# Count matrix of a four-layer graph network: the 98 strips written out on three engines, window entries read fourteen at a time

**Trace summary.** The page is one execution under the profiler, slowest core; times in us unless marked ns, Lnnn a source line. Parts: engine busy times, 40 slices in busy tenths (PEclk is TensorE's granted clock), DMA queues, the critical chain, the costliest instruction groups (busy, mean ns, idle before and its releaser), DMA issues. The chain is left out here.

```text
span 2552.5 us, 37847 instructions
## 1 busy us (share of the span) xinstructions
PE 2030.5 (80%) x7917; PEld 809.5 (32%) x7918; DVE 1694.7 (66%) x3433; ACT 771.7 (30%) x1532; POOL 796.3 (31%) x854
## 2 busy tenths in 40 slices
PE   4888877759979977877778787877762979998998
PEld 2333333324446511211111121211111445544454
DVE  6877776748865579998888898888981432331112
ACT  1012222220101155555555455555540111220000
POOL 3000000000000047777777777777773000000000
PEclk8999999979979955555555555555566999998999
DMA  2222222231122211111111111111113232221110
GB/s 84 80 78 75 76 72 74 73 85 50 54 80 66 55 15 16 19 18 20 17 20 16 20 19 18 20 17 20 17 21 86 78 105 76 70 83 32 60 27 25
DMA packets 198286, 123.51 MB, mean 48 GB/s; under 512 B 33689, under 2 KB 197659, under 8 KB 198249
## 3 DMA queue, kind: packets, MB, share of 16 engines
q1 hardware_dynamic: 164770, 106.66, 14.4%
q0 software_dynamic: 25600, 13.16, 3.9%
q10 hardware_dynamic: 7878, 3.22, 0.5%
HBM read 92.81 MB, written 30.14 MB: 48 GB/s over the span
## 5 line engine op out<-in xcount | busy, mean ns | idle before, releaser
L1339 POOL DMA_INDIRECT g_parts<-heads,at_rowno x768 | 734.6, 957 | 248.9 <-issue 245.3
L808 PE MATMUL g_agg<-g_AT,g_parts 128*128 (+1 forms) x2625 | 528.2, 362 | 40.9 <-PEq L873 31.7
L1395 PE MATMUL at_s_ps<-at_none,at_identb 128*128 128x448 bf16 x700 | 374.1, 534 | 218.3 <-ACT g_parts L1432 130.2
L1396 PE MATMUL at_s_ps<-at_ajp,at_pick 12*128 12x448 bf16 x700 | 372.4, 532 | 0.0
L808 PEld LDWEIGHTS g_agg<-g_AT,g_parts 128*128 128x128 bf16 x2625 | 260.5, 100 | 300.0 <-issue 40.1
L439 PE MATMUL bd_cnt_ps<-bd_hot_hd,bd_hot_lo 128*128 128x512 bf16 x542 | 206.6, 389 | 96.8 <-DVE bd_hot_hd L411 61.9
L411 DVE TENSOR_SCALAR bd_hot_hd<-bd_codes,bd_shifts,gi_places 128x800 bf16<-128x800 int16 x542 | 261.3, 482 | 0.0
L1432 ACT COPY at_S<-at_s_ps 128x448 f32<-128x448 f32 x350 | 181.6, 532 | 165.6 <-PE at_s_ps L1396 118.1
L410 DVE TENSOR_SCALAR bd_hot_lo<-bd_low,gi_lows 128x128 bf16<-128x128 int16 x542 | 136.3, 251 | 134.3 <-issue 89.0
L1395 PEld LDWEIGHTS at_s_ps<-at_none,at_identb 128*128 128x128 bf16 x700 | 73.6, 105 | 468.5 <-ACT g_parts L1432 229.8
L1432 ACT COPY g_parts<-at_s_ps 128x448 f32<-128x448 f32 x350 | 181.0, 531 | 130.2 <-PE at_s_ps L1396 122.1
(11 more groups left out here) (353 smaller groups left out, 2075.2 us busy)
## 6 DMA issues: line engine op xcount, KB each, us to landing
bd_ring<-in_edge_attr SPq DMA_DIRECT2D x271, 128.0 KB, 2.2
g_parts<-heads,at_rowno POOLq DMA_INDIRECT x800, 2.4
g_parts<-ptab SPq DMA_DIRECT2D x12, 672.0 KB, 5.9
ptab<-g_stage SPq DMA_DIRECT2D x14, 336.0 KB, 2.9
c_inv<-inv SPq DMA_DIRECT2D x14, 224.0 KB, 3.2
c_xT<-xT SPq DMA_DIRECT2D x14, 224.0 KB, 2.7
g_meT<-meT SPq DMA_DIRECT2D x14, 224.0 KB, 2.6
g_ind<-ind SPq DMA_DIRECT2D x14, 224.0 KB, 4.6
```

What stands on the lines that cost most here:

```text
L808: ins = nc.tensor.matmul(out, d["parts"][:, k, part, :], d["AT"][:, k, bass.ds(c * CH, CH)], start=(k == 0 and part == 0), stop=(k == KB - ...
L1339: nc.gpsimd.indirect_dma_start(G[:, k, :], None, heads, bass.IndirectOffsetOnAxis(ap=rowno[:, k:k + 1], axis=0)).then_inc(q[f"gath{half}"] ...
L1395: nc.tensor.matmul(s_ps[n % SIDES][:, 0:CH], identb[:], none[:, cols], start=True, stop=False)
L1396: nc.tensor.matmul(s_ps[n % SIDES][:, 0:CH], pick[:, h, :], ajp[:, cols], start=False, stop=True).then_inc(q["smm"], 1)
```

**Old kernel.**

- median of the runs: 2547.24 us
- time of the profiled execution: 2554.16 us
- its span: 2552.5 us
- TensorE, VectorE, ScalarE, GpSimd busy: 80%, 66%, 30%, 31%
- first and last start of `hot_lo` (L410), 542 in all: 43.1 and 535.1 us
- `hot_lo`, mean: 251 ns
- `hot_hd`, mean: 482 ns
- mean granted TensorE clock over the span: 0.78

**Reference program.**

```python
src = randint(50000, 0, 3125)
dst = (3125 * uniform(50000) ** 2).astype(int32)      # sorted
s   = segment_sum(x[src], dst, 3125)                  # = counts @ x
deg = segment_sum(ones, dst, 3125)
a   = segment_sum(edge_attr_128, dst, 3125)           # used by the third layer
```

**Modification.** The loop over windows is replaced by straight-line code on VectorE, TensorE and ScalarE: 98 copies of the window's body, with the window number a constant, and seven reads of fourteen table entries each. SyncE keeps a loop, now of seven rounds with fourteen bodies each, and reads fourteen entries at the head of a round. The inner loops over visits stay as they are on all engines.

```diff
--- before.py
+++ after.py
@@ -24,6 +24,7 @@
 D = 128
 WIN = 32
 NWIN = -(-N // WIN)
+ATONCE = 14
 NPAD = NWIN * WIN
 KB = -(-N // P)
 ROWS = KB * P
@@ -296,17 +297,28 @@
         return bounded(self.nc, self.eng.snap(self.reg), self.most)
 
 
-def windows(m, eng, wins, body):
+def windows(m, eng, wins, body, count=2):
 
 
     nc = m.nc
     lo, end = Held(m, eng, "lo", NT - 2 * GT), Held(m, eng, "end", NT)
-    with eng.Fori(0, NWIN, 2) as w0:
-        entries = window_entries(nc, eng, wins, bounded(nc, eng.snap(w0), NWIN - 2), 2)
-        for u, entry in enumerate(entries):
+    with eng.Fori(0, NWIN, count) as w0:
+        entries = window_entries(nc, eng, wins, bounded(nc, eng.snap(w0), NWIN - count), count)
+        for j, entry in enumerate(entries):
             lo.set(entry & 511)
             end.set(entry >> 9)
-            body(bounded(nc, eng.snap(w0 + u), NWIN - 1), u, lo.value, end.value)
+            body(bounded(nc, eng.snap(w0 + j), NWIN - 1), j % 2, lo.value, end.value)
+
+
+def every_window(m, eng, wins, body):
+
+
+    lo, end = Held(m, eng, "lo", NT - 2 * GT), Held(m, eng, "end", NT)
+    for first in range(0, NWIN, ATONCE):
+        for j, entry in enumerate(window_entries(m.nc, eng, wins, first, ATONCE)):
+            lo.set(entry & 511)
+            end.set(entry >> 9)
+            body(first + j, (first + j) % 2, lo.value, end.value)
 
 
 def window_entries(nc, eng, wins, first, count):
@@ -389,7 +401,7 @@
                     n.add(1)
                     due.add(8)
 
-            windows(m, sp, d["wins"], body)
+            windows(m, sp, d["wins"], body, ATONCE)
             sp.wait_ge(arrived[1], (n.value >> 1) * 16 + 8)
             sp.wait_ge(arrived[0], ((n.value + 1) >> 1) * 16)
             sp.sem_inc(attrs, 2)
@@ -416,7 +428,7 @@
                                             ALU.is_equal).then_inc(dots, 1)
                     n.add(1)
 
-            windows(m, dve, d["wins"], body)
+            every_window(m, dve, d["wins"], body)
             dve.wait_ge(emptied, NWIN + 2)
             vector(dve, nc.vector.tensor_reduce(most[:], d["bound"][:], AX.X, ALU.max))
 
@@ -453,7 +465,7 @@
                 with pe.Fori(pe.snap(lo + GT), end, GT):
                     visit(u, False)
 
-            windows(m, pe, d["wins"], body)
+            every_window(m, pe, d["wins"], body)
             tensor(pe)
 
         @block.scalar
@@ -474,12 +486,11 @@
                 waited(act, past_act)
                 act.dma_start(d["se"][bass.ds(w * WIN, WIN), :], seg[:, u, :]).then_inc(stored[u], 16)
 
-            with act.Fori(0, NWIN, 2) as w0:
-                entries = window_entries(nc, act, d["wins"], bounded(nc, act.snap(w0), NWIN - 2), 2)
-                for u, entry in enumerate(entries):
+            for first in range(0, NWIN, ATONCE):
+                for j, entry in enumerate(window_entries(nc, act, d["wins"], first, ATONCE)):
                     more.greatest(bounded(nc, (entry >> 9) - (entry & 511) + 1, NT) >> 1, 1)
                     visits.add(more.value)
-                    evacuate(bounded(nc, act.snap(w0 + u), NWIN - 1), u)
+                    evacuate(first + j, (first + j) % 2)
             for u in range(2):
                 act.wait_ge(stored[u], 16 * NWIN // 2)
```

**Effect.** The edit saved 0.6% of the run time.

The changed kernel takes 2532.07 us (median of four runs, 2529.36 to 2534.59) against 2546.79 us before: ratio 0.994, 95% interval 0.9923 to 0.9958, so 14.7 us or 0.6% faster. The profiled execution has a span of 2530.3 us (2552.5 before).

What follows compares the result with a forecast made beforehand. The prediction took the strips as bound by a barely buffered chain between VectorE and TensorE: 48 us saved, less about 12 for longer reads and about 7 for code fetching, gives 29 us, so 2518 us, between 2497 and 2552.

Steps and rivals of the forecast that it cites:

- the strips were bound by VectorE and TensorE alone: Strips: VectorE and TensorE pass work back and forth with hardly any buffer, so each round-head pause is paid in full.
- 48 us from 42 heads: Round heads: 49 become seven, so 42 VectorE pauses fall from 1.42 to about 0.27 us, saving 48 us.
- 8 to 17 us for the longer reads: Seven remaining heads: 84 further entries at an estimated 0.1 to 0.2 us each give back 8 to 17 us.
- waits for TensorE's reads: VectorE's waits for TensorE's reads, 40.5 us, were predicted to stay.
- 5 to 10 us for fetching straight-line code: Each window's new code: fetching it holds an engine a few times per table read, losing some 5 to 10 us.
- a stall of new code in every window: 98 stalls of about 0.6 us, 59 us against 36 gained, ending near 2570 us; chance of slower 0.16.

**Why the prediction held, and which step of it missed.**

The forecast was 2518 us (2497 to 2552); measured were 2532.07 us against 2546.79 before. Direction and range held; of 29 us expected, 14.7 came. That the range held is owed to its width: the pace that set the end was in none of the terms.

**The main cause of the outcome.** The change gained little because it shortened one of two chains by much and the other, which then set the end, by half as much. Both run side by side in the strips (the stage of 98 windows, from the first `hot_lo` to the last), and they were almost equally long. One is VectorE and TensorE passing the one-hot arrays: with SyncE's loop left out it needs 485.7 us on the code before and 449.0 on the changed code. The other is SyncE, which issues one transfer of edge attributes for each visit at the pace of its own instructions: 490.2 us before, 473.3 after. The strips took 492.3 and 473.6 us. The change took 36.7 us off the first chain and 16.9 off the second, and the second set the end. With SyncE alone put back to two entries the kernel took 2550.19 us, 1.0025 of the kernel before (1.0015 to 1.0035): no gain at all. With only SyncE changed it took 0.9994 (0.9985 to 1.0004): then the first chain held, and SyncE waited 8.5 us for TensorE where before it never did. The strips took 489.6 us there, 3.9 more than the first chain alone; that rest is not explained. Both had to shrink.

**The prediction said that the strips were bound by VectorE and TensorE alone, so that a pause at the head of a round was paid in full. This is the step that failed.** SyncE was left out. Its timeline before the change gives it away: 1.47 or 1.71 us between issues inside a window and up to 2.76 at the head of a round, no wait in it, 490 us from the first to the last, and never more than two visits ahead of VectorE in a ring of eight. TensorE hardly showed a wait for it (2.3 us in all); that all engines paused at their heads together is the likely reason.

**48 us from 42 heads, less 8 to 17 us for the longer reads: right, for the chain that it looked at.** The head is where a round begins and the table is read. A read of fourteen takes VectorE 1.3 to 1.6 us, or 3.2 us at three of the seven, against 0.53 for two (0.78 for the first); four times 0.79 and three times 2.66 make about 11 us. 48 less 11 is 37, and 36.7 us were measured with SyncE's loop left out. The agreement is partly luck. In those two kernels VectorE's pauses in "issue" fell by more, from 87.4 to 38.7 us, and its waits for TensorE's reads, which the prediction held constant, rose from 38.4 to 47.8.

**5 to 10 us for fetching straight-line code: not shown as such.** No row stood behind this term. With all four engines in loops of fourteen the kernel took 0.9936 (0.9919 to 0.9953) of the kernel before, the changed one 0.994 (0.9923 to 0.9958), which is no difference. In the strips about 3 us can be read (470.6 against 473.6 us), and they come in through SyncE, which waits 5.4 us for its transfers to land in the straight-line kernel and 0.3 us in the looped one. So reading fourteen at a time is what gained; writing the strips out added nothing that the runs resolve. The Trainium skill, "Runtime: NRT & Kernel Launch", section "Instruction fetch mechanics", holds that kernels prefer full unrolling where possible, one reason being that a taken branch can break the fetching ahead. Here inner loops with short jumps remained in both forms, and the looped one was no slower.

**SyncE's account**, from its gaps: a head costs it 1.05 us over a plain visit before, 48 of them 50.4 us. After, three heads cost 3.55, three 1.8, and the 42 changes of window that were heads before 0.2 each: 24.5 us. That would save 25.9 us; 16.9 were saved. Of the 9 us between, 5.4 are waits for transfers to land; the rest is an estimate by difference. It goes with gaps that are 0.1 to 0.3 us longer in the third and the tenth window of every round of SyncE's loop, with all engines in loops of fourteen too; their cause was not tested.

**The side that the prediction guarded against,** a stall of new code in every window and 2570 us, did not appear: after the first, the longest pauses of VectorE are at the three long table reads, 3.7 us each.

**What to carry to other kernels.**

When several engines walk the same loop, compute for each how long its own instruction stream takes from the first to the last step, also for the queue that only issues transfers; an engine that shows no wait at all is a suspect and not a bystander. If two are within a per cent or two of each other, undoing one side alone tells more than any list of waits. Before unrolling to save table reads, try reading more entries per round in the loop.

**What the runs showed of the hardware.**

A read of fourteen registers from SBUF takes 1.2 to 1.6 us or 2.9 to 3.4 us, on all four engines. The long reads were those that start at 56, 168 and 280 bytes of the table, the short reads at 0, 112, 224 and 336. The long ones are those that don't start at a multiple of 16 bytes of the table; seven places are few for a rule, but with each group at a multiple of 64 bytes all reads took 1.2 to 1.6 us. Two entries took 0.47 to 0.56 us wherever they began, and 0.68 to 0.78 us in each engine's first read.

After long pauses TensorE ran some visits at a lower clock. Around the first long head, and then in a stretch without one (the kernel after, busy time by stretch; the clock follows the counts of POOL):

```profile
180.00:200.00 20.00, 13.24 (x60) 5.33 (x58) 10.10 (x37) 3.20 (x9) 0.00 (x0) 0.83 0.24 68
335.00:410.00 75.00, 66.34 (x362) 27.96 (x360) 60.45 (x226) 24.24 (x69) 0.00 (x0) 1.00 0.29 81
```

The granted clock averages 0.83 of full speed there against 1.00; the matmul of 512 columns takes 0.61 to 0.64 us for some visits (1.2 GHz) instead of 0.39. 27 of the 542 ran so after the change, 18 of them behind the three long heads, and 4 before, all in the first two visits: the pauses of about 1.4 us at the other heads before the change left none.
